# A recurrence with a mixture of experts on one core: tables read four at a time, adds moved, weights in 32 transfers

### What is the reference?

```python
def reference(...):                       # x: (4, 512, 256), so 2048 tokens of 256
    x = x + _L0_attn_ref(_layernorm(x), ...)   # complex linear recurrence over 512 steps
    x = x + _L0_ffn_ref(_layernorm(x), ...)
    return x

def _L0_ffn_ref(x, gate_w, w11, w33, w22, sw1, sw2, sw3):
    E, INTER = (32, 128)
    G, TOPK_G, TOPK = (8, 4, 6)
    ...
    w, idx = _gate(xf, gate_w)            # 6 of 32 experts for each token
    c = jnp.zeros((T, E), xf.dtype).at[jnp.arange(T)[:, None], idx].add(w)
    g = jnp.einsum('td,eid->tei', xf, w11)
    u = jnp.einsum('td,eid->tei', xf, w33)
    act = jax.nn.silu(g) * u
    y = jnp.einsum('tei,te,edi->td', act, c, w22)
    shared = jax.nn.silu(xf @ sw1.T) * (xf @ sw3.T) @ sw2.T
    return (y + shared).reshape(x.shape)
```

### What does the change do?

Four parts. The engines read four table entries at a time into four registers, once in four steps, instead of one in every step. VectorE adds ten tiles (0 to 9) inside the loop, at most one add in a step, instead of twelve with two adds a step from tile 8 on; tiles 10, 11 and 15 are left to it behind the loop, and TensorE sums three tiles (12, 13, 14) instead of one. The loads of tiles 14 and 15 come in three pieces with a semaphore each, so that two of the six choices can be summed when a piece is there. The experts' weights come in 32 transfers of one expert (384 KB) each, instead of four of 5 to 11 experts.

```diff
-    PE_SUM = NT - 2
+    PE_SUMS = (12, 13, 14)
+    PE_SUM_BANKS = (4, 5, 0)
+    PIECES = 3
+    IN_PIECES = (14, 15)
-    ADD_AT = {0: 66, 1: 72, 2: 78, 3: 84, 4: 90, 5: 96, 6: 102, 7: 108, 8: 113, 9: 117, 10: 121, 11: 125}
-    ADD_RATE = {n: 1 if n < 8 else 2 for n in range(NT)}
+    ADD_AT = {0: 66, 1: 72, 2: 78, 3: 84, 4: 90, 5: 96, 6: 102, 7: 108, 8: 114, 9: 120}
+    QUADS = 4
...
             def late_experts(n, first, end):
-                sp.dma_start(W[:, first * EW:end * EW].rearrange("p (e w) -> p e w", w=EW),
-                             experts[:, first:end, :]).then_inc(s_wlate[n], 16)
+                for e in range(first, end):
+                    sp.dma_start(W[:, e * EW:(e + 1) * EW], experts[:, e, :]).then_inc(s_wlate[n], 16)
...
+                if slot % QUADS == 0:
+                    sp.reg_load(first_rows, tabs[0:1, bass.ds(j, QUADS)])
                 if taken is not None:
                     sp.wait_ge(s_xtp, taken)
                     sp.wait_ge(s_meta, taken)
-                row = sp.value_load(tabs[0:1, bass.ds(j, 1)], min_val=0, max_val=E * CAP - P)
+                row = sp.snap(first_rows[slot % QUADS], min_val=0, max_val=E * CAP - P)
                 sp.dma_start(xs[:, slot, :], bucket_ap[bass.ds(row, P), :]).then_inc(s_xs[slot], 16)
...
+                if n in IN_PIECES:
+                    part = TOPK * D // PIECES
+                    for q in range(PIECES):
+                        sp.dma_start(ring[:, q * part:(q + 1) * part],
+                                     choice_t[NT - 1 - n][:, q * part:(q + 1) * part]).then_inc(s_piece[n, q], 16)
...
-            def weights(j, r):
-
-                act.reg_load(expert, tabs[0:1, bass.ds(j + P, 1)])
-                first = act.snap(expert, min_val=0, max_val=(E - 1) * EW)
-                A(ws[:, r, :], W[:, bass.ds(first, KD * 2 * P)], ACT.Copy)
+            def weights(j, u):
+
+                if u % QUADS == 0:
+                    act.reg_load(experts_of, tabs[0:1, bass.ds(j + P, QUADS)])
+                first = act.snap(experts_of[u % QUADS], min_val=0, max_val=(E - 1) * EW)
+                A(ws[:, u % 2, :], W[:, bass.ds(first, KD * 2 * P)], ACT.Copy)
...
+                if u % QUADS == 0:
+                    dve.reg_load(columns, tabs[0:1, bass.ds(j + 2 * P, QUADS)])
...
                 dve.wait_ge(s_xs[row], loads)
-                col = dve.value_load(tabs[0:1, bass.ds(j + 2 * P, 1)], min_val=D, max_val=D + 2 * (E - 1))
+                col = dve.snap(columns[u % QUADS], min_val=D, max_val=D + 2 * (E - 1))
...
-                    if n in ADD_AT and ADD_AT[n] <= s < ADD_AT[n] + TOPK // ADD_RATE[n]:
-                        for _ in range(ADD_RATE[n]):
-                            add_choice(*divmod(adds["done"], TOPK))
+                for n in ADD_AT:
+                    if ADD_AT[n] <= s < ADD_AT[n] + TOPK:
+                        add_choice(n, s - ADD_AT[n])
...
-            def expert_into(j, u):
-
-                pe.reg_load(expert[u % 4], tabs[0:1, bass.ds(j + P, 1)])
+            def experts_into(j, u):
+
+                bank = u // QUADS % 2 * QUADS
+                pe.reg_load(expert[bank:bank + QUADS], tabs[0:1, bass.ds(j + P, QUADS)])
...
-            pe.wait_ge(s_y, BLOCKS)
-            pe.wait_ge(s_fin, PE_SUM)
-            pe.wait_ge(s_cin[PE_SUM], 16)
-            for k in range(TOPK):
-                mm(PS[:, 0, 0:D], ident[:], RINGS[:, PE_SUM % RING, k, :], start=(k == 0), stop=False)
-            mm(PS[:, 0, 0:D], ident[:], resid[:, PE_SUM, :], start=False, stop=True).then_inc(s_sump, 1)
+            for n, bank in zip(PE_SUMS, PE_SUM_BANKS):
+                if n not in IN_PIECES:
+                    pe.wait_ge(s_cin[n], 16)
+                for k in range(TOPK):
+                    if n in IN_PIECES and k % (TOPK // PIECES) == 0:
+                        pe.wait_ge(s_piece[n, k // (TOPK // PIECES)], 16)
+                    mm(PS[:, bank, 0:D], ident[:], RINGS[:, n % RING, k, :], start=(k == 0), stop=False)
+                mm(PS[:, bank, 0:D], ident[:], resid[:, n, :], start=False, stop=True).then_inc(s_sump, 1)
```

More of the change, by code:

```diff
@@ L108, in preln_recurrence_moe @@
         SN[last], CS[last], RHO[last] = unit(2), unit(2), unit()
+        LATE = (FIRST_PIECE - EARLY, SECOND_PIECE - FIRST_PIECE, E - SECOND_PIECE)
         AB = sb("turn_abs", [P, 2 * SEQ])
@@ L180, in preln_recurrence_moe @@
         PROD = [after_loop[:, n * SEQ:(n + 1) * SEQ] for n in range(4)]
-        SUMMED = after_loop[:, 0:D]
         scratch = [0]
@@ L273, in preln_recurrence_moe @@
         s_cin = [sem(f"choices_loaded{i}") for i in range(NT)]
+        s_piece = {(n, q): sem(f"choice_piece{n}_{q}") for n in IN_PIECES for q in range(PIECES)}
         s_fin = sem("token_tile_summed")
@@ L343, in _ @@
                     sp.dma_start(w_in_s, w_in.rearrange("(k p) n -> p k n", p=P)).then_inc(s_win, 16)
-            sp.dma_start(W[:, 0:EARLY * EW].rearrange("p (e w) -> p e w", w=EW), experts[:, 0:EARLY, :]).then_inc(s_wearly, 16)
+            for e in range(EARLY):
+                sp.dma_start(W[:, e * EW:(e + 1) * EW], experts[:, e, :]).then_inc(s_wearly, 16)
             sp.dma_start(sw13_s[:], sw13).then_inc(s_shw, 16)
@@ L377, in _ @@
             rows_scattered(0, EARLY_CHUNK + 1)
+            first_rows = [sp.alloc_register(f"first_row{q}") for q in range(QUADS)]
             def load_block(j, slot, taken):
+                if slot % QUADS == 0:
+                    sp.reg_load(first_rows, tabs[0:1, bass.ds(j, QUADS)])
                 if taken is not None:
@@ L392, in load_choices @@
                     sp.wait_ge(s_fin, n - RING + 1)
-                sp.dma_start(RINGS[:, n % RING].rearrange("p k d -> p (k d)"), choice_t[NT - 1 - n]).then_inc(s_cin[n], 16)
+                ring = RINGS[:, n % RING].rearrange("p k d -> p (k d)")
+                if n in IN_PIECES:
[3 more added lines that the diff above has]
+                                     choice_t[NT - 1 - n][:, q * part:(q + 1) * part]).then_inc(s_piece[n, q], 16)
+                else:
+                    sp.dma_start(ring, choice_t[NT - 1 - n]).then_inc(s_cin[n], 16)
             for j in range(EARLY_BLOCKS):
@@ L409, in _ @@
                     load_choices(n)
-            for n in range(NT):
-                if n not in LOAD_AT and n != PE_SUM:
-                    sp.wait_ge(s_fin, n + 1 if n < PE_SUM else n)
+            by_vector = [n for n in range(NT) if n not in PE_SUMS]
+            for n in by_vector:
+                if n not in ADD_AT:
+                    sp.wait_ge(s_fin, by_vector.index(n) + 1)
                     sp.dma_start(out_d[n], resid[:, n, :]).then_inc(s_out, 16)
-            sp.wait_ge(s_out, 16 * (NT - len(LOAD_AT) - 1))
+            sp.wait_ge(s_out, 16 * (len(by_vector) - len(ADD_AT)))
         @block.gpsimd
@@ L648, in silu @@
                 A(sg[:, r, :], PS[:, 2 + r, 0:P], ACT.Silu).then_inc(s_sg, 1)
-            expert = act.alloc_register("expert_of_block")
-            def weights(j, r):
-                act.reg_load(expert, tabs[0:1, bass.ds(j + P, 1)])
-                first = act.snap(expert, min_val=0, max_val=(E - 1) * EW)
-                A(ws[:, r, :], W[:, bass.ds(first, KD * 2 * P)], ACT.Copy)
+            experts_of = [act.alloc_register(f"expert_of_block{q}") for q in range(QUADS)]
+            def weights(j, u):
[3 more added lines that the diff above has]
+                A(ws[:, u % 2, :], W[:, bass.ds(first, KD * 2 * P)], ACT.Copy)
             def rows_t(j, r):
@@ L669, in step @@
                 if not isinstance(s, int) or s < BLOCKS:
-                    weights(s, u % 2)
+                    weights(s, u)
                     rows_t(s, u % 2)
@@ L679, in _ @@
             act.wait_ge(s_tab, 1)
-            act.wait_ge(s_wearly, 16)
+            act.wait_ge(s_wearly, 16 * EARLY)
             for n in range(3):
-                act.wait_ge(s_wlate[n], 16)
+                act.wait_ge(s_wlate[n], 16 * LATE[n])
             for s in range(LP):
@@ L690, in _ @@
                 step(s, s)
-                if stored in ADD_AT and ADD_AT[stored] + TOPK // ADD_RATE[stored] + 1 <= s:
+                if stored in ADD_AT and ADD_AT[stored] + TOPK + 1 <= s:
                     store(stored)
                     stored += 1
-            for n in range(stored, len(LOAD_AT)):
+            for n in range(stored, len(ADD_AT)):
                 store(n)
[L696 to L700, removed]
+            for q, n in enumerate(PE_SUMS):
+                act.wait_ge(s_sump, q + 1)
+                A(resid[:, n, :], PS[:, PE_SUM_BANKS[q], 0:D], ACT.Copy).then_inc(s_fin_act, 1)
+                act.wait_ge(s_fin_act, q + 1)
+                act.dma_start(out_d[n], resid[:, n, :]).then_inc(s_out_act, 16)
+            act.wait_ge(s_out_act, 16 * (len(ADD_AT) + len(PE_SUMS)))
         @block.vector
@@ L1066, in _, with take_meta @@
             shared_out(3)
-            def take_meta(j, row, slot, loads, scattered):
```

(45 more changed lines are left out.)

### What did one profiled run look like?

One profiled execution on the slowest core, in us unless ns is written; L12 is line 12 of the kernel. 1 busy time (PEld: TensorE's weight loads), 2 busy tenths in 40 slices (PEclk: granted clock), 3 DMA queues, 4 the chain that ended last, 5 costly groups with the idle time before them and its releaser, 6 DMA issues.

```text
span 513.5 us, 9449 instructions
## 1 busy us (share of the span) xinstructions
PE 389.7 (76%) x2120; PEld 304.9 (59%) x2121; DVE 297.3 (58%) x1017; ACT 259.4 (51%) x585; POOL 228.9 (45%) x242
## 2 busy tenths in 40 slices
PE   3769669479870766954887889888878988897864
PEld 2535356358460533623776878777777977786753
DVE  4768789999846216803344444444445755566683
ACT  2777967685702203001455656555555755574530
POOL 2000006447773774771154545454545645553550
PEclk9988787957776776996999999999999999999996
DMA  8950001213398851332355455444578769767734
GB/s 270 398 195 0 0 1 65 89 44 111 123 382 355 317 208 71 128 128 77 102 159 152 141 153 161 148 141 146 142 239 271 241 170 307 239 203 226 230 137 164
DMA packets 41852, 87.72 MB, mean 171 GB/s; under 512 B 7204, under 2 KB 32295, under 8 KB 41296
## 3 DMA queue, kind: packets, MB, share of 16 engines
q1 hardware_dynamic: 28384, 54.77, 33.8%
q0 software_dynamic: 10704, 30.07, 15.9%
q10 hardware_dynamic: 2720, 2.40, 1.4%
HBM read 49.81 MB, written 39.71 MB: 174 GB/s over the span
## 4 chain that ended last, share of the span: by engine, by line
PE 49%; DVE 17%; issue 11%; ACT 9%; DMA 6%; another core or an unknown queue 4%; DVEq 1%; SPq 1%; POOL 1%; ACTq 0%; POOLq 0%
PE PS L1348 20%; PE PS L1355 10%; PE PS L1340 5%; DMA payload_and_xn_t<-choice_rows 3%; PE PS L1168 3%; PE PS L1214 3%; DMA resid<-in_x 2%; PE PS L1287 2%; PE PS L1236 2%; PE PS L1191 2%; ACT L636 1%; DVE block_hidden_t L1079 1%; DVEq L1073 1%; ACT block_silu_t L648 1%
## 5 line engine op out<-in xcount | busy, mean ns | idle before, releaser
L454 POOL DMA_INDIRECT bucket_rows<-payload_and_xn_t,dest x96 | 100.0, 1042 | 129.6 <-DVE dest L916 101.6
L1348 PE MATMUL PS<-block_rows_t,block_gate_up_weights 128*128 128x128 f32 x1016 | 138.1, 279 | 2.3 <-ACT block_rows_t L661 1.8
L1348 PEld LDWEIGHTS PS<-block_rows_t,block_gate_up_weights 128*128 128x128 f32 x1016 | 124.5, 193 | 6.2 <-ACT block_rows_t L661 4.1
L1355 PE MATMUL PS<-expert_weights,block_hidden_t 128*128 x254 | 80.0, 397 | 32.9 <-DVE block_hidden_t L1079 30.6
L470 POOL DMA_INDIRECT choice_rows<-block_out_s,block_meta x64 | 63.7, 996 | 81.8 <-DVE block_out_s L1085 60.7
L656 ACT ACTIVATE block_gate_up_weights<-expert_weights 128x512 f32 x127 | 80.1, 631 | 24.6 <-issue 18.8
L1079 DVE TENSOR_TENSOR block_hidden_t<-block_silu_t,PS 128x128 f32<-128x128 f32 x127 | 36.4, 286 | 62.4 <-ACT block_silu_t L648 51.7
L648 ACT ACTIVATE block_silu_t<-PS 128x128 f32<-128x128 f32 x127 | 34.8, 274 | 73.4 <-PE PS L1348 69.9
L1355 PEld LDWEIGHTS PS<-expert_weights,block_hidden_t 128*128 128x128 f32 x254 | 38.6, 192 | 39.7 <-issue 39.6
L661 ACT ACTIVATE block_rows_t<-PS 128x256 f32<-128x256 f32 x127 | 47.1, 371 | 15.6 <-PE PS L1340 15.4
L1340 PE MATMUL PS<-ident,block_rows_s 128*128 128x128 f32 x254 | 48.8, 274 | 1.4 <-DVE resid L957 1.3
(11 more groups left out here) (212 smaller groups left out, 521.9 us busy)
## 6 DMA issues: line engine op xcount, KB each, us to landing
block_rows_s<-bucket_rows SPq DMA_DIRECT2D x127, 160.0 KB
payload_and_xn_t<-choice_rows SPq DMA_DIRECT2D x16, 768.0 KB, 4.4
bucket_rows<-pad_rows SPq DMA_DIRECT2D x1, 5120.0 KB, 26.6
expert_weights<-in_experts SPq DMA_DIRECT2D x1, 4224.0 KB
expert_weights<-in_experts SPq DMA_DIRECT2D x1, 3456.0 KB
expert_weights<-in_experts SPq DMA_DIRECT2D x1, 2688.0 KB, 18.7
resid<-in_x SPq DMA_DIRECT2D x4, 512.0 KB, 9.0
expert_weights<-in_experts SPq DMA_DIRECT2D x1, 1920.0 KB, 14.8
```

Source lines behind the costliest of these rows:

```text
L454: nc.gpsimd.indirect_dma_start(out=bucket_ap[:, :], out_offset=bass.IndirectOffsetOnAxis(ap=dest[:, t, k:k + 1], axis=0), in_=PAY[:, t, :] ...
L1348: ins = mm(PS[:, 2 + r, g * P:(g + 1) * P], ws[:, r, (2 * k + g) * P:(2 * k + g + 1) * P], xT[:, r, k * P:(k + 1) * P], start=(k == 0), st ...
L1355: mm(PS[:, 6 + r, 0:D], hh[:, r, :], W[:, bass.ds(w + KD * 2 * P, D)], start=True, stop=True).then_inc(s_yp, 1)
```

### How long did it take before?

| what | us |
|---|---|
| device time, median of 3 | 531.65 |
| the three times | 515.46, 531.78, 531.65 |
| profiled execution, its own time | 515.46 |
| profiled execution, its span | 513.5 |
| PE busy in the span | 389.7 (76%) |
| DVE busy | 297.3 (58%) |
| ACT busy | 259.4 (51%) |
| POOL busy | 228.9 (45%) |
| chain that ended last: PE | 49% |
| chain: DVE, issue, ACT | 17%, 11%, 9% |

### What was predicted before the run?

The prediction took the 127 blocks, with TensorE's stops at its expert register read, and what follows them as the bound. Gains of 6 + 4 + 3 = 13 us off 531.65 gave 518 us, range 500 to 531.

### Did it help?

New time over old: 0.9626, so faster.

The changed kernel takes 504.51 us (median of 12 runs, 495.66 to 517.07) and the kernel before, run beside it, 523.13 us (12 runs, 515.46 to 534.97): ratio 0.9626, 95% interval 0.9531 to 0.9721, so faster by 2.8 to 4.7%. The profiled execution took 502.18 us, its span is 500.4 us. The executions of one and the same kernel lie some 4% apart here, so a single profile shows where time can go, and only the timed rounds show how much.

What follows compares the result with a forecast made beforehand.

Steps and rivals of the forecast that it cites:

- The reads on TensorE: In the looped blocks, one register read in four steps on TensorE shortens its stops: counted 6 us, 0 to 20 possible.
- the excess of 0.47 us a step: Looped steps: 2.02 us each against 1.55 of TensorE's own work; lifting a quarter over 64 steps brings some 7 us.
- The looped part: The 64 looped steps, 2.02 us each, where about every third takes 1.5 us more; the reads' 6 us were counted there.
- The adds and the pieces: Steps 113 to 127: 3 us from single adds, one or two from tile 8's later start; the end some 3 us sooner.
- only two adds follow the last landing: Behind the blocks, with the last tile in three pieces, only 0.9 us of adds remain; the end comes some 3 us sooner.
- The 32 transfers: Before the blocks, the weights land before the blocks start and change nothing that the end hangs on.
- The rival: Four-register reads cost four single reads, 28 further issues delay blocks 5 us; about 531 us. Within 2%: 0.34; no separate chance.

### Why the direction was right, the size near by luck, and the reasons mostly not

The forecast was 518 us, 13 to 14 us under the 531.65 first measured; it came to 504.51 against 523.13 beside it, 18.6 us less. That the gain came so near was luck: the term for the reads was too small, those for the adds and the end of the kernel too large, and the reads were priced on an engine that doesn't carry their cost.

The main cause of the measured outcome is that the engines read their table entries four at a time, without the run-time range check that SyncE and VectorE made in every block. With this part alone the kernel took 515.8 us where the kernel before took 532.6 (ratio 0.969, 0.961 to 0.977), 16.8 us less; with everything but this part it took 528.1 (ratio 0.9996), 4.6 us less by the medians of all runs.

**The reads on TensorE: wrong place.** The prediction saw the down product stop for 1.4 us every third block, found TensorE's own register read beside the stop, and gave 6 us to reading there once in four steps. (It took a quarter of the excess of 0.47 us a step for that; three reads of four are gone, so by its own argument it would have been three quarters, some 23 us.) With TensorE's reads batched alone the kernel took 530.5 us against 531.8 (ratio 0.999, 0.990 to 1.008), and with all but TensorE's batched 520.0 (ratio 0.987, 0.978 to 0.995). The failing step was to price the suspect by where it stands. In its place the runs show the reads of SyncE, ScalarE and VectorE, 11.8 us by the medians.

No single row of the page carries that price. The one that stands out is 43.6 us of idle time ahead of VectorE's 127 small copies, released by nothing the profile names: in it VectorE's queue read a register (306 ns), worked on it (190 ns) and checked it (23 ns) in every block. But with VectorE's reads batched alone this idle time fell to 4.2 us and the first sixteen blocks still took 29.6 us; with SyncE's alone it stayed at 42.2 and they took 26.5 (30.9 to 32.0 in the five kernels that keep both, check and all). In the changed kernel the copy waited 4.6 us, and the product behind it 104.4 us where it had waited 62.4 before.

**The looped part: not where the two profiles differ.** The gain was counted on the 64 steps of the hardware loop at 2.02 us each. From the 17th to the 65th block the profile before has 94.3 us and the one after 93.5, 1.96 and 1.95 a step. What moved between these two was the first sixteen blocks, 30.9 us before and 24.5 after. In the profiles of the five kernels that keep the single, checked reads on SyncE, ScalarE and VectorE (the kernel before; the adds alone, the transfers alone, both together; TensorE's batched alone) TensorE issued 163 or 164 instructions in the first 25 us; with the check alone taken out it was 176, with VectorE's reads batched 173, with SyncE's 180, with all three 183, with all four 175, and in the changed kernel 195. So the order of the counts isn't the order of the times, and the start alone, 6.4 us here, doesn't make up the 16.8 us, nearly three times the 6 of the forecast.

Where the rest went two profiles can't tell, as the profiled execution of the kernel before was the fastest of its twelve. Over all eleven profiles (granted clock 1.00 up to the 65th block, 0.96 to 1.00 from there to the last): from the 65th block to the last the five kernels whose SyncE no longer checks its entry (the changed one, all reads batched, all but TensorE's, SyncE's alone, the check alone out) took 117.6 to 120.3 us, the kernel before 119.1, and the other five 122.7 to 126.7. From VectorE's first product to the end of the span it was, in the same order, 252.6 to 262.8 us, 262.4, and 266.5 to 273.6. That points to SyncE and to the later blocks as well. It is one profile of each and not shown by the times, where SyncE's reads alone gave a ratio of 0.997 (0.991 to 1.003).

**The adds and the pieces: right sign, too large.** The prediction had 4 us for single adds and the later start of a tile, and 3 us for the pieces at the end, 7 together. Adds and pieces alone brought 3.0 us (529.6 against 532.6; ratio 0.992, 0.985 to 0.999). The last fourteen steps between VectorE's products, where 3 us were to come from single adds, took 28.7 us before and 27.9 after.

For the pieces, the step "only two adds follow the last landing" failed, and with it that the last landing comes no later. SyncE needed 3.10 us to issue six pieces where two whole tiles had taken 1.18, and the last piece landed 8.6 us after the last scatter had, where the whole tile took 6.6. The second piece came so shortly before the third that four adds ran in one go (1.87 us). From the last scatter's landing to VectorE's last add it was 9.4 us before and 9.8 after, so the pieces brought VectorE nothing. The end became shorter on TensorE, whose sum had ended last before and was at the lower clock (5.11 us for twelve matmuls, 2.75 after). From the last block product to the end it was 18.0 us before and 16.9 after; in the three profiles with adds and pieces it is 16.9 each time, in the eight without 17.0 to 19.1.

**The 32 transfers: right.** They were to have no effect; alone they took 532.2 us against 532.6 (ratio 1.005, 1.000 to 1.011).

**The rival: its first half is refuted, and nothing bears out its second.** It said that reading four registers would cost four single reads. TensorE's read of four took 333 ns at the median and of one 302. It also had the blocks start 5 us later for the 28 further transfers; with the transfers alone the kernel wasn't slower by the medians (532.2 against 532.6).

What stays open: the parts of the batched reads. Taking only the range check out on VectorE and SyncE, at the same number of reads, gave 0.982 (0.970 to 0.994), 5.0 us by the medians, against 0.969 and 16.8 us for all of it; so the check is part of the cost, and the intervals are too wide to say how much. On SyncE and VectorE the batched read also moved ahead of the waits of its block. No run separates that from there being fewer reads. VectorE alone (0.996, 0.988 to 1.003) and SyncE alone (0.997, 0.991 to 1.003) are each too small to be told from nothing, and together with ScalarE they are 0.987; whether they need one another, and what ScalarE or TensorE adds once the others are batched, wasn't settled. Nor is it known what starts the stops of every third block: a count of the pauses over 2.25 us between two products of VectorE gives 34 before and 36 after, so the change doesn't remove them except at the start, and there the reads aren't shown to do it alone: of the five pauses in the first sixteen blocks before, four are left in the profile with all reads batched and nothing else, and none in the changed kernel.

### What carries over to other kernels?

In a loop whose blocks each need a value from a table, read several entries into several registers at once and drop the run-time range check that a checked load adds, on every engine that does it: together this took 16.8 of 532.6 us here. Such work can stand in the profile as idle time "issue" ahead of a small instruction, but the size of that idle time is no price: it went from 43.6 to 4.2 us on VectorE alone, and the kernel's time hardly moved. Before putting a price on a suspect, batch or remove it on one engine alone: the read that stood next to the stop brought nothing. Splitting a last transfer into pieces helps only as far as the pieces land apart, and the further issues can make the last one land later.

### What did the runs show of the hardware that was not expected?

- A register read of four table entries took 333 to 346 ns at the median and one of a single entry 302 to 306, on TensorE and VectorE, so most of the price is by the instruction.
- The check of a value took only 23 ns by itself on VectorE, but with the register work of 190 ns ahead of it, it was what kept the small copy waiting: without the check on VectorE and SyncE, 7.5 us of idle time were left of 43.6, with the same 306 ns read in every block.
- At a stop TensorE's completion signal came 2.0 us after the modelled end of the matmul that it belongs to (261.48 and 263.48 us in the kernel before), and four such signals came within 0.2 us. Why isn't known.
- Six issues of 256 KB took SyncE 3.10 us, two of 768 KB 1.18.
- TensorE's sum of one tile took 5.11 us for twelve matmuls in the kernel before, after 8.75 us without work, and 2.75 us in the changed kernel, where it follows the last block at once. The granted clock, before, in the stretch of the sum, and after:

```profile
505.00:511.00 6.00, 5.54 (x14) 4.19 (x14) 2.55 (x6) 0.07 (x1) 0.00 (x0) 0.58 0.37 141
```

```profile
484.40:490.60 6.20, 6.20 (x29) 5.15 (x28) 5.40 (x13) 0.38 (x1) 2.27 (x3) 1.00 0.22 62
```

At 0.58 most of the sum ran at the lower level of 1.2 GHz, at 1.00 all of it at 2.4. The Trainium skill, "TensorE: Matmul & The Clock Gate", section "Part 1: The HAM clock gate (the "warmup" mystery)", has the throttled clock as the default that activity releases, and the two sums agree with it. In this kernel the sums right behind the last matmuls, with no pause between, kept the higher clock.
